# Memory attention: the weighted sum of 16 gathered rows, on VectorE alone or shared with TensorE

## The diff under test

VectorE sums picks 0 to 7 only, into a buffer of its own (`half_sum`), at every second of the former places. ScalarE makes eight 128 x 128 diagonal matrices of the weights of picks 8 to 15 (`spread_weights`). TensorE multiplies these rows by the matrices and the half sum by the identity, all adding up in one PSUM bank (`combine`): the key half is turned in the same product, with the rows as the stationary operand, and the value half is not. ScalarE copies keys and values from PSUM to `kv` in one operation (`copy_kv`). The transpose of the keys on TensorE and the copy of it to `kT` go, and the scores read `kv` directly. A slot of rows is now freed by TensorE's last product. Weights and indices get 8 slots instead of 4, the weights of the key search lie in the ring buffer, and the small softmax on ScalarE moves from the start of a step to its end.

```diff
-            half_w = sb("half_w", [DK, H8 * 2, P], scope=p0)
-            half_k = sb("half_k", [DK, H8 * 2, KEYS], scope=p0)
+            half_w = ring[0:DK, 2, :].rearrange("p (k d) -> p k d", d=P)
+            half_k = ring[0:DK, 3, :].rearrange("p (k d) -> p k d", d=KEYS)
...
+            diag = sb("pick_diag", [P, 2, TOP // 2, P], scope=p0)
+            half_sum = sb("half_sum", [P, 2, 2 * P], scope=p0)
...
-                    dve.memset(kT[:, :], 0.0)
...
+                    def combine(r, c):
+
+                        slot = c % SLOTS
+                        pe.wait_ge(S["diag_set"], r * ROUND + c + 1)
+                        pe.wait_ge(S["sim_cp"], r * ROUND + c + 7)
+                        half_n = TOP // 2
+                        for k in range(half_n + 1):
+                            if k < half_n and k % 4 == 0:
+                                pe.wait_ge(rows_in[slot][2 + k // 4], r * (ROUND // SLOTS * 64) + (c // SLOTS + 1) * 64)
+                            if k == half_n:
+                                pe.wait_ge(S["half_set"], r * ROUND + c + 1)
+                            row = rows[:, slot, half_n + k, :] if k < half_n else half_sum[:, c % 2, :]
+                            scale = diag[:, c % 2, k, :] if k < half_n else ident[:, :]
+                            pe.matmul(bank[4][:, 2 * KEYS:2 * KEYS + P], row[:, 0:P], scale, start=(k == 0), stop=(k == half_n))
+                            ins = pe.matmul(bank[4][:, 2 * KEYS + P:2 * KEYS + 2 * P], scale, row[:, P:2 * P],
+                                            start=False, stop=(k == half_n), skip_group_check=True)
+                        ins.then_inc(S["ws_done"], 1)
...
-                        pe.transpose(bank[4][:, 2 * KEYS:2 * KEYS + P], kv[:, half, t, 0:P], ident[:, :]).then_inc(S["kt_mm"], 1)
...
-                            keys_and_scores(r, c - 1)
+                            scores(r, c - 1)
                             sim(r, c + 5)
                             output(r, c - 2)
+                            combine(r, c)
...
-                    def copy_keys(r, c):
-                        act.wait_ge(S["kt_mm"], r * ROUND + c + 2)
-                        act.copy(tile(kT, c % NT), bank[4][:, 2 * KEYS:2 * KEYS + P]).then_inc(S["kt_cp"], 1)
+                    def copy_kv(r, c):
+                        _, half, t = place(c)
+                        act.wait_ge(S["ws_done"], r * ROUND + c + SLOTS + 1)
+                        act.copy(kv[:, half, t, :], bank[4][:, 2 * KEYS:2 * KEYS + 2 * P]).then_inc(S["kv_cp"], 1)
+
+                    def spread_weights(r, c, ks):
+
+                        act.wait_ge(S["w_set"], r * ROUND + c + 1)
+                        for k in ks:
+                            ins = act.mul(diag[:, c % 2, k - TOP // 2, :], ident[:, :], w16[:, c % (2 * SLOTS), k:k + 1])
+                        if k == TOP - 1:
+                            ins.then_inc(S["diag_set"], 1)
...
                         for c in range(ROUND):
-                            softmax16(r, c + 3)
                             exponentials(r, c - 2)
+                            copy_kv(r, c - 1)
...
-                            copy_keys(r, c - 1)
                             copy_sims(r, c + 5)
+                            spread_weights(r, c + 1, range(TOP // 2, 3 * TOP // 4))
                             output(r, c - 2)
+                            spread_weights(r, c + 1, range(3 * TOP // 4, TOP))
+                            softmax16(r, c + 3)
...
-                        row, w, acc = rows[:, t % SLOTS, k, :], w16[:, t % SLOTS, k:k + 1], kv[:, half, t, :]
+                        row, w, acc = rows[:, c % SLOTS, k, :], w16[:, c % (2 * SLOTS), k:k + 1], half_sum[:, c % 2, :]
+                        if k == 0:
+                            dve.wait_ge(S["w_set"], r * ROUND + c + 1)
+                            dve.wait_ge(S["ws_done"], r * ROUND + c + 3)
...
-                        if k < TOP - 1:
+                        if k < TOP // 2 - 1:
                             K["sum"] = done(ins)
                         else:
-                            ins.then_inc(S["ws_done"], 1)
+                            ins.then_inc(S["half_set"], 1)
...
                             def pick(k):
-                                add_pick(r, c, k)
+                                if k % 2 == 0:
+                                    add_pick(r, c, k // 2)
+                            dve.wait_ge(S["ws_done"], r * ROUND + c + 1)
                             topk(r, c + 3, pick)
```

More of the change, by code:

```diff
@@ L1635, in build @@
             wo = sb("wo", [P, H8 + 1, P], scope=p0)
-            qT, kT, prob = (ring[:, k, :] for k in range(3))
+            qT, prob = ring[:, 0, :], ring[:, 2, :]
             probT = ring[:, 3, :].rearrange("p (t d) -> p t d", t=NT)
@@ L1712, in build @@
                 e_sum = sb("e_sum", [P, 2], scope=s2)
-                w16 = sb("w16", [P, SLOTS, TOP], scope=s2)
-                row_i = sb("row_i", [P, SLOTS, TOP], I32, s2)
+                w16 = sb("w16", [P, 2 * SLOTS, TOP], scope=s2)
+                row_i = sb("row_i", [P, 2 * SLOTS, TOP], I32, s2)
                 s_diag = sb("s_diag", [P, P], scope=s2)
@@ L1719, in build @@
                 names = ("sim_mm", "sim_cp", "sim_read", "tk_in", "tk_out", "idx_ready", "ws_done", "wq_in", "q_mm", "q_cp",
-                         "kt_mm", "kt_cp", "s_mm", "mx", "exd", "tr_mm", "pt_cp", "pv", "o_cp", "y_mm", "y_acc", "dstep", "act_step")
+                         "w_set", "diag_set", "kv_cp", "half_set", "s_mm", "mx", "exd", "tr_mm", "pt_cp", "pv", "o_cp", "y_mm", "y_acc", "dstep", "act_step")
                 S = {k: sem("at_" + k, s2) for k in names}
@@ L1757, in _ @@
                                 pool.indirect_dma_start(rows[:, t % SLOTS, k, :], None, io["tables"],
-                                                        bass.IndirectOffsetOnAxis(ap=row_i[:, t % SLOTS, k:k + 1], axis=0)).then_inc(rows_in[t % SLOTS][k // 4], 16)
+                                                        bass.IndirectOffsetOnAxis(ap=row_i[:, t % (2 * SLOTS), k:k + 1], axis=0)).then_inc(rows_in[t % SLOTS][k // 4], 16)
                 @block.tensor
@@ L1767, in sim, with scores @@
                                   start=True, stop=True).then_inc(S["sim_mm"], 1)
-                    def scores(c):
-                        t = c % NT
+                    def scores(r, c):
+                        _, half, t = place(c)
+                        pe.wait_ge(S["kv_cp"], r * ROUND + c + 2)
+                        if t == 0:
+                            pe.wait_ge(S["q_cp"], r * 8 + c // NT * 4 + 4)
                         for b in range(banks_of(t)):
-                            w = min(CW, (t + 1) * P - b * CW)
-                            ins = pe.matmul(bank[b][:, 0:w], tile(qT, t), kT[:, b * CW:b * CW + w], start=True, stop=True)
+                            w = min(4, t + 1 - 4 * b)
+                            ins = pe.matmul(bank[b][:, 0:w * P].rearrange("p (t d) -> p t d", d=P), tile(qT, t),
+                                            kv[:, half, 4 * b:4 * b + w, 0:P], start=True, stop=True)
                         ins.then_inc(S["s_mm"], 1)
+                    def combine(r, c):
[14 more added lines that the diff above has]
+                        ins.then_inc(S["ws_done"], 1)
                     def queries(r, head):
@@ L1809, in _ @@
                     pe.matmul(bank[7][:, 2 * P:3 * P], oT[:, :], wo[:, 0, :], start=True, stop=True).then_inc(S["y_mm"], 1)
-                    scores(-2)
+                    for b in range(banks_of(NT - 2)):
+                        w = min(CW, (NT - 1) * P - b * CW)
+                        ins = pe.matmul(bank[b][:, 0:w], tile(qT, 0), qT[:, 0:w], start=True, stop=True)
+                    ins.then_inc(S["s_mm"], 1)
+                    pe.matmul(bank[4][:, 2 * KEYS:2 * KEYS + 2 * P], tile(qT, 0), qT[:, 0:2 * P], start=True, stop=True).then_inc(S["ws_done"], SLOTS)
+                    pe.wait_ge(S["ws_done"], SLOTS)
                     pe.sem_inc(S["q_mm"], 4)
@@ L1818, in _ @@
                                 queries(r, c // NT)
-                            keys_and_scores(r, c - 1)
+                            scores(r, c - 1)
                             sim(r, c + 5)
                             output(r, c - 2)
+                            combine(r, c)
                     pe.wait_ge(S["exd"], H8 * NT + 1)
-                    keys_and_scores(H8 // 2, -1)
+                    scores(H8 // 2, -1)
                     output(H8 // 2, -2)
@@ L1866, in _ @@
                             softmax16(0, n - 2)
+                    spread_weights(0, 0, range(TOP // 2, TOP))
                     with act.Fori(0, H8 // 2) as r:
                         for c in range(ROUND):
-                            softmax16(r, c + 3)
                             exponentials(r, c - 2)
+                            copy_kv(r, c - 1)
                             if c % NT == 1:
```

(25 more changed lines are left out.)

## The computation

```python
x = x + _L3_gnn_ref(_layernorm(x, axis=-1), adj, L3_gnn_W, L3_gnn_b)
x = x + _L3_ffn_ref(_layernorm(x, axis=-1)[None], L3_ffn_Wq_pk, L3_ffn_pk_keys, L3_ffn_Wq, L3_ffn_keys_table, L3_ffn_values_table, L3_ffn_Wo)[0]

# in _L3_ffn_ref: b = 1, n = 2048, DIM = 128, HEADS = 8, 16 picks
q = (x @ Wq).reshape(b, n, HEADS, DIM) * DIM ** (-0.5)
kv_scores, indices = _pk(x, Wq_pk, pk_keys)
offsets = jnp.arange(HEADS, dtype=indices.dtype) * NUM_KV
ind = indices + offsets[None, None, :, None]
k = jnp.einsum('bnhk,bnhkd->bnhd', kv_scores, keys_table[ind])
v = jnp.einsum('bnhk,bnhkd->bnhd', kv_scores, values_table[ind])
sim = jnp.einsum('bihd,bjhd->bhij', q, k)
...
attn = jax.nn.softmax(sim, axis=-1)
out = jnp.einsum('bhij,bjhd->bhid', attn, v)
out = out.transpose(0, 2, 1, 3).reshape(b, n, HEADS * DIM)
return out @ Wo
```

## Where the time went without the edit

| | |
|---|---|
| time, median of 3 executions | 4136.85 us (4135.53 to 4141.35) |
| span of the profiled execution (no time of its own is on record) | 4154.9 us |
| busy: TensorE (matmul) / VectorE / ScalarE / GpSimd | 2308.5 / 2707.5 / 838.8 / 2155.3 us |
| gathers by GpSimd (line 1757) | 2048, 986 ns each |
| weighted sums by VectorE (line 1908) | 1920, 479 ns each |
| DMA | 402.46 MB, mean 97 GB/s |

### One profiled run, no edit

One profiled execution on the slowest core, in us unless ns is written; L12 is line 12 of the kernel. 1 busy time (PEld: TensorE's weight loads), 2 busy tenths in 40 slices (PEclk: granted clock), 3 DMA queues, 4 the chain that ended last, 5 costly groups with the idle time before them and its releaser, 6 DMA issues. The chain is left out here.

```text
span 4154.9 us, 38701 instructions
## 1 busy us (share of the span) xinstructions
PE 2308.5 (56%) x8603; PEld 1352.1 (33%) x8604; DVE 2707.5 (65%) x9650; ACT 838.8 (20%) x2176; POOL 2155.3 (52%) x2268
## 2 busy tenths in 40 slices
PE   8799469487799833453462453354344345345345
PEld 3333244236446422332231232232232223123124
DVE  7655332547324287777777777777777777777775
ACT  0265110010023111221121121121122122112112
POOL 0000110113200077777777777777777777777773
PEclk9899778659898966775775675676576577677567
DMA  4220114015431433333333333333333333333332
GB/s 150 85 81 31 47 54 165 9 38 165 125 129 42 137 97 102 103 102 102 102 103 102 101 103 103 103 104 102 101 102 103 102 103 104 102 103 102 103 102 62
DMA packets 179884, 402.46 MB, mean 97 GB/s; under 512 B 43707, under 2 KB 92867, under 8 KB 170948
## 3 DMA queue, kind: packets, MB, share of 16 engines
q0 software_dynamic: 103424, 279.19, 23.6%
q1 hardware_dynamic: 62404, 114.47, 8.1%
q10 hardware_dynamic: 13824, 6.30, 0.5%
HBM read 392.84 MB, written 6.95 MB: 96 GB/s over the span
## 5 line engine op out<-in xcount | busy, mean ns | idle before, releaser
L1757 POOL DMA_INDIRECT table_rows<-in_tables,row_i x2048 | 2020.0, 986 | 639.3 <-issue 623.1
L1908 DVE SCALAR_TENSOR_TENSOR kv<-table_rows,w,kv 128x256 f32<-128x256 f32 x1920 | 920.1, 479 | 604.8 <-DMA table_rows<-in_tables,row_i 604.5
L1786 PE MATMUL psum<-ident,kv 128*128 128x128 f32 x129 | 58.0, 449 | 1269.8 <-ACT ring L1845 1269.8
L1773 PE MATMUL psum<-ring 128*128 128x512 f32 (+3 forms) x656 | 471.0, 875 | 49.5 <-ACT ring L1849 49.5
L1786 PEld LDWEIGHTS psum<-ident,kv 128*128 128x128 f32 x129 | 22.8, 177 | 1297.0 <-issue 1205.4
L1803 PE MATMUL psum<-ring,kv 128*128 128x128 f32 x2238 | 298.0, 289 | 88.3 <-ACT ring L1856 75.3
L1844 ACT ACTIVATE ring<-psum,neg_m 128x1792 f32<-128x1792 f32 (+14 forms) x122 | 137.4, 1126 | 1023.9 <-DVE neg_m L2000 1023.7
L1803 PEld LDWEIGHTS psum<-ring,kv 128*128 128x128 f32 x2238 | 271.2, 198 | 124.9 <-ACT ring L1856 113.4
L1773 PEld LDWEIGHTS psum<-ring 128*128 128x128 f32 x656 | 183.8, 303 | 278.9 <-issue 190.3
L772 POOL MEMSET zero<- 128x2560 f32 x1 | 2.2, 2232 | 467.5 <-POOLq L155 467.5
L635 PE MATMUL psum<-a_pos,G_pos 128*128 128x512 f32 x384 | 183.0, 613 | 19.0 <-DVE m_neg L568 19.0
(11 more groups left out here) (532 smaller groups left out, 4393.2 us busy)
## 6 DMA issues: line engine op xcount, KB each, us to landing
ring<-in_adjT SPq DMA_DIRECT2D x80, 1024.0 KB, 4.9
table_rows<-in_tables,row_i POOLq DMA_INDIRECT x2048, 2.8
node_w<-in_fff_w SPq DMA_DIRECT2D x192, 64.0 KB, 2.1
node_w<-in_fff_w ACTq DMA_DIRECT2D x96, 64.0 KB, 2.0
node_w<-in_fff_w POOLq DMA_DIRECT2D x96, 64.0 KB, 2.3
ew<-in_moe_w SPq DMA_DIRECT2D x8, 514.0 KB, 3.9
l_ew<-in_l_ew SPq DMA_DIRECT2D x1, 1536.0 KB
h_scat<-zero SPq DMA_DIRECT2D x1, 1280.0 KB, 5.3
```

What stands on the lines that cost most here:

```text
L1757: pool.indirect_dma_start(rows[:, t % SLOTS, k, :], None, io["tables"], bass.IndirectOffsetOnAxis(ap=row_i[:, t % SLOTS, k:k + 1], axis=0) ...
L1773: ins = pe.matmul(bank[b][:, 0:w], tile(qT, t), kT[:, b * CW:b * CW + w], start=True, stop=True)
L1908: ins = dve.scalar_tensor_tensor(out=acc, in0=row, scalar=w, in1=acc, op0=ALU.mult, op1=ALU.add)
```

## Timing with the edit

Faster: a run takes 0.82% less time than it did.

The changed kernel takes 4104.51 us (median of 4 executions, 4099.54 to 4107.18); the kernel before, beside it, 4138.32 us (4135.53 to 4141.35). The ratio is 0.9918, 95% interval 0.9906 to 0.9931: 33.8 us or 0.8% faster. The two profiled executions differ by more than the medians (spans of 4154.9 and 4105.3 us), because the one of before was a long one, longer than the four executions timed here; later executions of the same kernel lay between 4134 and 4161 us.

The account below looks back on a forecast made before the run. The prediction took GpSimd's 2,048 gathers to set the loop's pace. Perhaps 15 us back from shorter gathers, against some 5 us more in the tail, made about 10 us less: 4127 us, range 4085 to 4185.

Parts of the forecast that it names:

- GpSimd sets the pace, and VectorE's freed time turns into waiting: Memory-attention loop: 2,048 gathers of 986 ns set the pace; eight removed sums, 3.8 us per tile, mostly become longer VectorE waits.
- TensorE and ScalarE have room, and four row slots are slack enough: Same loop: TensorE busy 146, ScalarE 65 of 320 us; four row slots leave about two tiles of slack.
- the 18 products of a tile: TensorE's new matrix products in each loop tile, at 289 ns each, some 5 us.
- The gathers held by sums hide some 74 us: Gathers starting during a VectorE sum take 1.22 us; the 986 ns mean hides about 36 ns x 2,048 = 74 us.
- "Perhaps 15 us" of it back, "not half": Of the 74 us of gather delay, perhaps 15 us returns with 7 sums per tile instead of 15; not half.
- the right sign of the forecast: Whole kernel: faster by over 0.2% at 0.48, within 0.2% at 0.19, slower by over 0.2% at 0.33.
- The tail gets 5 us longer: After the last gather, the last tile's products and copy add some 5 us.
- The strongest way to the other side, sums meeting one start after another, 4210 us: Loop sums spaced by about a gather's period delay three more gathers per tile, 77 us; slower by over 0.2%: 0.33.

## Review

### Why the prediction was right, and where its reason was not

**The main cause.** GpSimd's 2,048 gathers, back to back with 0.30 us between them, set the pace of the loop before and after. A gather whose first part meets a VectorE instruction with two tensor inputs in SBUF is held until that instruction ends: of the 397 gathers over 1.00 us before, 395 began while one ran, and gathers without one took 0.948 us on average. The change moved the sums that stay on VectorE to places where they meet fewer starts: the gathers' mean fell from 986 to 965 ns, 43.3 us in the two profiles, and the time fell by 33.8 us (0.9918). Two runs show that it is the places: the old kernel with half of its sums left out, the rest at the new places, two waits fewer on VectorE and no new work on TensorE, ran at 0.9897 of the time before (gathers 961 ns); the changed kernel with nothing but its sums moved back to the old places ran at 1.0050 (986 ns).

- **GpSimd sets the pace, and VectorE's freed time turns into waiting.** Right. VectorE became 373 us less busy; it waited 193 us more for rows and 108 us for ScalarE's small softmax, which was moved to the end of a step; in the profiles of these two kernels and six variants of them the span follows the gathers' busy time, and the rest of it stays within 7.3 us.
- **TensorE and ScalarE have room, and four row slots are slack enough.** Right. The price of the products was too low: the 18 products of a tile, put at some 5 us, are 36 instructions in the profile, two for each product, and kept TensorE busy for 942 us, 7.4 us per tile. It had no effect: GpSimd never waited for a row slot, and the longest gap between gathers in the loop's steady part stayed 0.3 us.
- **The gathers held by sums hide some 74 us.** Right in size: by the timeline 77.7 us in gathers of over 1.00 us, 67.5 us of it to sums and the rest to the search for the picks.
- **"Perhaps 15 us" of it back, "not half", as 7 sums stay of 15.** This term was mis-sized, and the reasoning by number was the wrong step: in the profiles gathers lost 37.1 us after instead of 77.7, 40.6 us less. The sums that left had cost only 12.5 us; leaving them out of the old kernel gave 1.0005, nothing at all. What came back came from picks 0 to 7: 55.0 us lost to them before, 20.6 us after. I counted the sums, and should have asked of each one where it starts against the gathers. The rows were at hand: VectorE waits for rows at fixed picks, so each sum behind a wait starts at nearly the same distance from a gather in every tile. Pick 7 met a start in 117 of 128 tiles, and that could be read ahead of time. So the right sign of the forecast was in part luck: the sums that left would have given nothing by themselves, and the new places of the others, which gave the gain, had been put down only as something that might cost time.
- **The tail gets 5 us longer.** Wrong in sign: from the last gather's end to the end it took 45.0 us instead of 52.5 in these two profiles. The old kernel with half its sums at the new places, without the tail's extra products, took 43.7 us there, the changed kernel with the old places 50.0 us. The cause was not followed up; it is 7 us of 4,100.
- **The strongest way to the other side, sums meeting one start after another, 4210 us (its sum, 4137 + 77, gives 4214).** It did not happen in the changed kernel, but it is real. With eight spare sums put into the empty places the kernel took 4221.2 us (1018 ns per gather), more than the kernel before, which has as many; with eight operations of one input there instead, 4151.6 us, because they pushed two comparisons of the search for the picks onto the gathers' starts.

The forecast of 4127 us lay 22 us above the time: the miss in the size of the delays (some 25 us) and in the tail (some 12 us), less the 16 us by which the two spans differ more than the medians.

What stays open is how far the gain depends on the present spacing. An operation of 0.4 us more or less between two sums can bring the delays back, as the eight added one-input operations did.

### What to carry to other kernels

Where gathers issued by GpSimd set the pace, look first at how long one takes when nothing disturbs it and at the mean: the difference times the count is what VectorE's two-input operations cost, and it is paid on the critical path even by an engine that has time to spare. Removing such operations need not help, and adding harmless ones can hurt; what counts is whether they run when a gather starts, which is fixed by the last wait ahead of them. So move them behind a wait to a part of the gather's period that is free, or use an operation with one tensor input, and check by the gathers' mean: finding maxima held no gather here, but the scaling of a tile's first row, which has one input too, held the few that began while it ran.

### What the runs showed of the hardware that was not expected

- A gather is held by what runs at its start, not by what starts later. A sum that began 0.20 us after the gather's start left it at 0.94 us, one that began 0.08 us ahead made it 1.22 us. In the changed kernel 103 gathers were held by one sum and no other two-input operation; nearly always their excess over 0.946 us is the time from 0.12 or 0.13 us after their start to the sum's end. Sums (f32, two inputs in SBUF), the comparisons `hot` (bf16, two inputs) and the sum of score pairs (f32, two inputs) hold a gather. Finding the 8 largest of 256 numbers (one input, 416 ns) does not: 361 gathers met one of the eight that were added to the changed kernel, and none took over 0.96 us. Two inputs of which one lies in PSUM do not either (114 gathers in the kernels before and after, at most 0.96 us). The Trainium skill, page "SBUF — State Buffer", section "Who interferes with whom", says that a VectorE instruction with two SBUF inputs contends with a GpSimd instruction that reads SBUF, and one with at most one input, outside the two-port modes, does not. The traces agree, with 1.22 against 0.94 to 0.96 us; the gather's indices (`row_i`) lie in SBUF. The scaling of a tile's first row (`tensor_scalar`, f32, one tensor input) does hold a gather: the five that began 0.09 to 0.17 us into one, before and after, took 1.00 to 1.07 us, by the same count to its end. Whether it ran in a two-port mode no run shows.
- The Trainium skill, page "SBUF — State Buffer", section "Summary: rules for kernel authors", says that of two such instructions the second one to issue is blocked until the first has finished. For the gather as the second this is what the traces show. For the sum as the second they show no block: 749 of the 896 sums of the changed kernel began while a gather was in progress and took 0.476 us on average and 0.49 us at most, as long as those that began in a gap (0.476 us on average). Here the measurement decides.
- Two comparisons back to back can hold a gather through both: in the two kernels with eight spare operations 186 gathers lost 0.46 us each to the pair. In the kernel before, and in the changed kernel with its sums at the old places, the same pair held 60 and 117 gathers through the first comparison alone, 0.13 to 0.14 us each. What decides between the two is not known.
- TensorE's granted clock in the stretch from 2880 to 3200 us was 0.68 of full speed before and 0.85 after, a mean over its two levels, with TensorE busy 146 us before and 195 us after. It had no part in the result: the old kernel with half its sums at the new places had 0.68 in that stretch and the lowest time but one of all kernels here.
